# Wider instructions on VectorE and GpSimd, sums kept by an adding DMA, and two fewer native tiles in a three-layer interaction kernel

## The chip, the cores and the metric

The kernel runs on one core of a Trainium2 chip. The metric is the device time of one execution in microseconds (us), as the median of several executions.

## The reference

The input x is (512 rows, 39 fields, 16 columns d). Each of three layers multiplies every field of x with every channel of the layer before, column by column, and contracts the products with a weight matrix (everything is fp32):

```python
h = x
for W, b in layers:                                  # 128 output channels each
    z = jnp.einsum('bfd,bgd->bfgd', x, h)
    cur = relu(jnp.einsum('bfgd,fgl->bld', z, W.reshape(39, Fk, 128)) + b[None, :, None])
    h, direct = cur[:, :64], cur[:, 64:]             # the last layer: direct = cur
out = concatenate(directs, axis=1).sum(-1)           # sum over d: (512, 256)
```

## The kernel before, in words

**Chunks and tiles.** The 16 columns d are 16 chunks. In a chunk a tile is 128 pairs (field, channel) on the partitions by 512 rows: 7 tiles for layer 0 (each pair of fields once), 20 for layer 1, 20 for layer 2. A tile is one product on VectorE, x times h, where h lies in PSUM, and then matmuls on TensorE that add it into the layer's accumulator `acc`.

**Two ways to multiply in fp32.** A *native* tile (N) is one fp32 matmul of z with `wn`; the profile shows it as two records. A *split* tile is rounded by ScalarE to fp32r (`zh`, the high half, line 472), the remainder `zl` is what is left over, and TensorE does three faster matmuls: zh with wh, zl with wh, zh with wl. The remainder is made by GpSimd from z in SBUF (P, line 593), or by VectorE from `zv` in PSUM (V, line 397; for the one small tile of step 17 line 394). `MIX` says for each group of two tiles how many are V, P and N: VV, PP, PN (its first tile P, its second N), V1.

**Order of the work.** A chunk has 24 steps, each a group of two tiles (step 17 has one). `STEPS` writes them out: steps 0 to 9 are layer 1 (groups 0 to 7, 9, 8), steps 10 to 13 are the last four groups of layer 2 of the chunk before (6, 7, 9, 8), steps 14 to 17 are layer 0 of the next chunk, steps 18 to 23 are the first six groups of layer 2. Each engine runs all steps in this order, so each is a queue of its own:

- VectorE: `make` (line 384) for the product of a step, and for a V group the `split` one step later; the small one of step 17 comes after step 19.
- ScalarE: `round_products` (line 472) step by step. Ahead of step 16's rounding stand the three ReLUs of layer 1 (`relu_out`: two copies of h, line 482, and the direct half, line 486), ahead of step 20 the ReLU of layer 2 (`relu_last`, line 493), ahead of step 22 the three ReLUs of layer 0, which make h for the next chunk. `copy_x3` (line 500) follows the rounding of step 17. In the last full chunk, which lacks steps 14 to 17, the ReLUs of layer 1 stand ahead of step 18.
- GpSimd: `split_products` (line 593) for P tiles, one instruction a step, and one addition to `sum01` (line 607, after step 1) and one to `sum2` (line 600, after step 21).
- TensorE: `group` (line 696).
- SyncE issues all loads of x, two chunks ahead (lines 266, 270, 273).

The first chunk's tiles of layers 1 and 2 are native throughout. Iterations 1 to 12 are a loop; 13 to 16 are written out behind it, 16 having only steps 10 to 13 (the last groups of layer 2).

**Buffers.** z and zl share a ring of twelve groups (a product waits for `group_used` twelve groups back), zh has a ring of eight (three tiles for two groups), zv has one place.

```python
STEPS = ([(1, g, 0) for g in ORDER] + [(2, g, -1) for g in ORDER[TAIL:]]
         + [(0, g, 1) for g in range(4)] + [(2, g, 0) for g in ORDER[:TAIL]])
...
if s == (STEP[2, 0] if number and i in (0, D - 1) else A_LAST + LAG[1]):
    relu_out(1, i, ...)
if s == C_LAST + LAG[0] and not (number and i > D - 2):
    relu_out(0, i, ...)
round_products(i, s)
```

Of the kernel before, what the change touches and what calls it, by code (L numbers as in the profile page):

```python
# [37 lines left out]
RING = 12  # L38
HIGHS = 8

# [8 lines left out]
       1: [VV, PN, PP, PN, VV, PN, PP, PN, PN, PS],  # L49
       2: [PP, PN, VV, PN, PP, PN, VV, PN, PN, PS]}  # L50

# [10 lines left out]
A_LAST, B_LAST, C_LAST = STEP[1, ORDER[-1]], STEP[2, ORDER[-1]], STEP[0, 3]  # L62
STEADY = 1
HIGH, WHOLE, LOW = range(3)
assert len(STEPS) % RING == 0 == len(STEPS) % HIGHS

# [51 lines left out]
def zh_at(i, s):  # L118

    slot = (groups_over(i if isinstance(i, int) else STEADY, s) - 1) % HIGHS  # L120
    return slot // 2 * 3 + slot % 2 * 2


SPLIT, NATIVE = {}, {}
for _layer in (0, 1, 2):
    for _t in range(TILES[_layer]):
        _v, _p, _n = MIX[_layer][_t // GROUP]
        assert _v + _p + _n == tiles_of(_layer, _t // GROUP)
        assert _v + _p <= 2 - STEP[_layer, _t // GROUP] % 2
        _to = SPLIT if _t % GROUP < _v + _p else NATIVE  # L130
        _to[_layer, _t] = len(_to)
# [65 lines left out]
def cin_kernel(nc, x3_rows, xr_rows, x_rows, w0a, w0b, w1, w1n, w2, w2n, b, ident_dram, out):  # L197
    with ExitStack() as ctx:
# [15 lines left out]
        zl = sb("zl", [P, RING, GROUP, B], F32R)  # L214
        zh = sb("zh", [P, HIGHS // 2 * 3, B], F32R)
        wh = sb("wh", [P, len(SPLIT), L], F32R)
        wl = sb("wl", [P, len(SPLIT), L], F32R)
        wn = sb("wn", [P, len(NATIVE), L], F32)
        direct01 = sb("direct01", [P, B], F32)
        direct2 = sb("direct2", [P, B], F32)  # L220
        sum01 = sb("sum01", [P, B], F32)
        sum2 = sb("sum2", [P, B], F32)
        bias = sb("bias", [P, 3], F32)
# [6 lines left out]


        stage = xb[1][:].rearrange("p t (a l) -> p (t a) l", l=L)
        x_in = [[sem(f"x_in{k}_{g}") for g in range(5)] for k in range(2)]
# [14 lines left out]

        added01, added2 = sem("added01"), sem("added2")
        blank_ready, cleared, less_ready = sem("blank_ready"), sem("cleared"), sem("less_ready")  # L250
# [103 lines left out]
        def _(dve):  # L354
            def make(i, s, par):

                layer, g, off = STEPS[s]
                v, _, _ = mix(i, s)
                rw, n, slot = P, tiles_of(layer, g), slot_of(i, s)
                over = groups_over(i, s)  # L360
                if layer == 0 and isinstance(i, int) and i < 0 and g == 0:
                    dve.wait_ge(xr_first, 16)
                    dve.wait_ge(x3_ready, 1)
                elif layer == 0:
                    dve.wait_ge(xr_in[g // XLOAD], 16 * (i + 2))
                    if g == 0:
                        dve.wait_ge(x3_ready, i + 2)
                else:

                    nth = (i + off) // 2 if isinstance(i, int) else (i + off - (par + off) % 2) // 2  # L370
                    dve.wait_ge(x_in[(par + off) % 2][g // XLOAD], 16 * (nth + 1))
                    if g == 0:
                        dve.wait_ge(h_ready[layer], 2 * (i + 1))
                if v:
                    if not (isinstance(i, int) and vect_over(i, s) == 1):
                        dve.wait_ge(vect_split, vect_over(i, s) - 1)
                    to = zv[0:rw, 0:n, :]
                else:
                    if not (isinstance(i, int) and over <= RING):
                        dve.wait_ge(group_used, over - RING)  # L380
                    to = z[0:rw, slot, 0:n, :]
                t0 = GROUP * g
                xs = xr if layer == 0 else xb[(par + off) % 2]
                dve.tensor_tensor(to, xs[0:rw, t0:t0 + n, :], h[layer][0:rw, :].unsqueeze(1).to_broadcast([rw, n, B]),  # L384
                                  ALU.mult).then_inc(z_made, 1)

# [14 lines left out]
            def iteration(i, par):  # L401

                split_after = {}
                for s in steps_of(i):
                    make(i, s, par)
                    if mix(i, s)[0]:
                        split_after[s + (1 if s != C_LAST else 0 if isinstance(i, int) and i < 1 else 2)] = s
                    if s in split_after:
                        split(i, split_after.pop(s))
                for s in split_after.values():  # L410
                    split(i, s)


            dve.memset(sum01[:], 0.0).then_inc(cleared, 1)
            dve.memset(sum2[:], 0.0).then_inc(cleared, 1)
            folded, first = stage_at(0, 0), STEP[0, 0]
# [16 lines left out]
            dve.wait_ge(group_used, groups_over(D - 1, A_LAST))  # L433
            dve.wait_ge(added01, D)
            dve.scalar_tensor_tensor(sum01[H:L, :], acc[1][H:L, :], less[H:L, 1:2], sum01[H:L, :],
                                     ALU.max, ALU.add).then_inc(added01, 1)
            dve.wait_ge(group_used, groups_over(D - 1, B_LAST))
            dve.wait_ge(added2, D - 1)
            dve.scalar_tensor_tensor(sum2[:], acc[2][:], less[:, 2:3], sum2[:], ALU.max, ALU.add).then_inc(added2, 1)
            dve.wait_ge(added2, D)  # L440
            dve.wait_ge(group_used, groups_over(D, B_LAST))  # L441
# [10 lines left out]
        def _(act):  # L452
# [21 lines left out]
            def relu_out(layer, i, h_free, group, direct):  # L474

                act.wait_ge(group_used, group)
                if layer == 1:
                    act.wait_ge(added01, i + 1)
                if h_free is not None:
                    act.wait_ge(z_made, h_free)  # L480
                for half in range(2):
                    act.activation(h[layer + 1][half * H:(half + 1) * H, :], acc[layer][0:H, :], ACT.Relu,  # L482
                                   bias=bias[0:H, layer:layer + 1]).then_inc(h_ready[layer + 1], 1)
                if layer == 1 and isinstance(i, int) and i == D - 1:
                    return
                act.activation(direct, acc[layer][H:L, :], ACT.Relu,  # L486
                               bias=bias[H:L, layer:layer + 1]).then_inc(acc_read[layer], 1)

            def relu_last(i):

                act.wait_ge(group_used, groups_over(i, B_LAST))
                act.wait_ge(added2, i)
                act.activation(direct2[:], acc[2][:], ACT.Relu, bias=bias[:, 2:3]).then_inc(acc_read[2], 1)
# [61 lines left out]
        def _(pool):  # L555
# [29 lines left out]
            def split_products(i, s):  # L585

                _, p, _ = mix(i, s)
                rw, slot = P, slot_of(i, s)
                if p == 0:
                    return  # L590
                pool.wait_ge(zh_ready, rounded_over(i, s))
                hi = zh[0:rw, zh_at(i, s):zh_at(i, s) + p, :]
                pool.tensor_tensor(zl[0:rw, slot, 0:p, :], z[0:rw, slot, 0:p, :], hi.bitcast(F32),  # L593
                                   ALU.subtract).then_inc(pool_split, 1)

            def add_last(i):

                pool.wait_ge(acc_read[2], i)
                pool.wait_ge(added2, i)
                pool.tensor_tensor(sum2[:], sum2[:], direct2[:], ALU.add).then_inc(added2, 1)  # L600

            def add_first(i):

                pool.wait_ge(acc_read[1], i + 1)
                pool.wait_ge(acc_read[0], i + 2)
                pool.wait_ge(added01, i + 1)
                pool.tensor_tensor(sum01[:], sum01[:], direct01[:], ALU.add).then_inc(added01, 1)  # L607

            def iteration(i):
                number = isinstance(i, int)  # L610
                for s in steps_of(i):
                    split_products(i, s)
                    if s == 1 and not (number and i < 1):
                        add_first(i - 1)
                    if s == B_LAST + LAG[2] + 1 and not (number and (i < 1 or i == D - 1)):
                        add_last(i)

# [3 lines left out]
            pool.wait_ge(bias_in, 16)  # L621
            pool.wait_ge(cleared, 2)
            pool.tensor_scalar(less[:], bias[:], -1.0, None, ALU.mult).then_inc(less_ready, 1)
# [5 lines left out]
            split_weights(2, W2_ORDER, SPLIT_GROUPS[0] + SPLIT_GROUPS[1])  # L629
            with pool.Fori(0, (D - 4) // 2) as pair:  # L630
                iteration(2 * pair + 1)
# [8 lines left out]
        def _(pe):  # L640
# [83 lines left out]
            pe.wait_ge(ident_in, 16)  # L724
            pe.wait_ge(added01, D + 1)
            for k in range(B // P):
                mm = pe.transpose(acc[1][:, k * L:(k + 1) * L], sum01[:, k * P:(k + 1) * P], ident[:])
            mm.then_inc(turned, 1)
            for n in range(2):
                pe.wait_ge(added2, D + 1 + n)  # L730
                for k in range(half_rows):
# [50 lines left out]
```

## Time and profile before

| | |
|---|---|
| median of 3 runs | 561.61 us (561.34 to 561.96) |
| the profiled execution | 562.05 us, its span 560.3 us |
| TensorE busy | 554.9 us, 99% of the span, granted clock 0.999 |
| VectorE busy | 534.8 us, 95% |
| GpSimd busy | 514.9 us, 92% |
| ScalarE busy | 388.4 us, 69% |
| DMA | 122.41 MB, 218 GB/s over the span |

The profile is of one execution. Busy time is the union of an engine's instructions; two instructions in a row on VectorE, ScalarE or GpSimd overlap by about 0.1 us in the records, so the distance between starts is what one costs in a row of several. The end of a matmul is modelled, so for TensorE too the distances between starts are to be read.

### The profile page before, as it was taken

Reading aid. Unit: us, or ns where it says so; the run is one execution under the profiler, and the core shown is the slowest. Engines: PE = TensorE matmul, PEld = TensorE weight load, DVE = VectorE, ACT = ScalarE, POOL = GpSimd, SP = SyncE. Lnnn points to the kernel's source line nnn. Section 1 sums busy time; section 2 is a strip of 40 time slices with the busy share of each in tenths; the row PEclk is TensorE's granted clock in tenths of the full one; section 3 lists DMA queues with packets and bytes.
Section 4 is the critical chain, followed back from the end, with each engine's and each line's share of the span. In section 5 each row is a group of like instructions: output and inputs, shape, how many; then the busy total and the mean of one; then the engine's idle time right before and its main releaser. Section 6 shows DMA issues by size and latency. Waiting matters only on the chain. (4 is left out here: it accounts for less than half of the span.)

```text
span 560.3 us, 7782 instructions
## 1 busy us (share of the span) xinstructions
PE 554.9 (99%) x2013; PEld 377.5 (67%) x2013; DVE 534.8 (95%) x484; ACT 388.4 (69%) x517; POOL 514.9 (92%) x336
## 2 busy tenths in 40 slices
PE   8999999999999999999999999999999999999997
PEld 3455677777776777777767767676676766767664
DVE  4689999999999999999999999999999999999985
ACT  2355786967769686786967769586786957768552
POOL 2287999999999999999999999999999999999995
PEclk9999999999999999999999999999999999999999
DMA  8996992936739184581927639194582927530001
GB/s 315 425 412 239 425 418 78 369 120 254 271 102 369 53 340 184 191 333 59 366 99 275 249 122 361 47 354 163 212 312 75 368 82 287 220 134 17 2 1 37
DMA packets 21103, 122.41 MB, mean 218 GB/s; under 512 B 2400, under 2 KB 3552, under 8 KB 8928
## 3 DMA queue, kind: packets, MB, share of 16 engines
q1 hardware_dynamic: 21088, 122.24, 57.1%
q8 instruction: 6, 0.10, 0.1%
q14 instruction: 9, 0.07, 0.0%
HBM read 121.70 MB, written 0.52 MB: 218 GB/s over the span
## 5 line engine op out<-in xcount | busy, mean ns | idle before, releaser
L593 POOL TENSOR_TENSOR zl<-z,zh 128x512 fp32r<-128x512 f32 (+1 forms) x273 | 461.5, 1735 | 16.8 <-ACT zh L472 16.6
L384 DVE TENSOR_TENSOR z<-xb,h_in 128x1024 f32<-128x1024 f32 x259 | 304.8, 1214 | 9.2 <-ACT h_in L530 4.1
L472 ACT ACTIVATE zh<-z 128x512 fp32r<-128x512 f32 (+1 forms) x273 | 214.6, 796 | 105.1 <-DVE z L384 93.4
L696 PE MATMUL acc<-zl,wh 128*128 128x512 f32 x531 | 247.1, 521 | 0.1
L696 PE MATMUL acc<-zh,wh 128*128 128x512 f32 x546 | 212.9, 394 | 0.0
L696 PE MATMUL acc<-zh,wl 128*128 128x512 f32 x500 | 196.7, 393 | 0.0
L696 PE MATMUL acc<-z,wn 128*128 128x512 f32 x334 | 170.3, 591 | 0.0
L696 PEld LDWEIGHTS acc<-zh,wh 128*128 128x128 f32 x546 | 102.8, 188 | 57.6 <-issue 31.7
L696 PEld LDWEIGHTS acc<-zl,wh 128*128 128x128 f32 x531 | 99.3, 188 | 56.5 <-issue 33.4
L472 ACT ACTIVATE zh<-zv 128x1024 fp32r<-128x1024 f32 (+1 forms) x91 | 87.2, 958 | 38.8 <-DVE zv L384 37.7
L696 PEld LDWEIGHTS acc<-zh,wl 128*128 128x128 f32 x500 | 93.7, 187 | 22.7 <-issue 0.5
L397 DVE TENSOR_TENSOR zl<-zv,zh 128x1024 fp32r<-128x1024 f32 x76 | 93.0, 1224 | 0.4
L384 DVE TENSOR_TENSOR zv<-xb,h_in 128x1024 f32<-128x1024 f32 x61 | 74.7, 1224 | 0.6
L696 PEld LDWEIGHTS acc<-z,wn 128*128 128x128 f32 x334 | 62.8, 188 | 14.1
L384 DVE TENSOR_TENSOR z<-xr,x3p 128x1024 f32<-128x1024 f32 (+1 forms) x34 | 40.6, 1198 | 3.6 <-DMA xr<-in_xr_rows 3.5
L482 ACT ACTIVATE h_in<-acc,bias 64x512 f32<-64x512 f32 x62 | 40.1, 646 | 1.2
L696 PE MATMUL acc<-z,xb 128*128 128x512 f32 (+2 forms) x78 | 35.2, 600 | 0.5 <-DVE xb L420 0.2
L580 POOL TENSOR_TENSOR wl<-xb,wh 128x128 fp32r<-128x128 f32 (+1 forms) x23 | 12.5, 578 | 21.5 <-ACT wh L460 21.4
L384 DVE TENSOR_TENSOR zv<-xr,x3p 128x1024 f32<-128x1024 f32 (+1 forms) x30 | 28.7, 956 | 0.2 <-DMA xr<-in_xr_rows 0.2
L696 PEld LDWEIGHTS acc<-z,xb 128*128 128x128 f32 (+2 forms) x78 | 14.2, 189 | 20.8 <-issue 19.7
L486 ACT ACTIVATE direct<-acc,bias 64x512 f32<-64x512 f32 x30 | 20.6, 685 | 0.7
L607 POOL TENSOR_TENSOR sum<-sum,direct 128x512 f32<-128x512 f32 x15 | 19.7, 1311 | 0.0
(36 smaller groups left out, 85.9 us busy)
## 6 DMA issues: line engine op xcount, KB each, us to landing
xb<-in_x_rows SPq DMA_DIRECT2D x80, 1024.0 KB, 5.0
xr<-in_xr_rows SPq DMA_DIRECT2D x15, 1024.0 KB, 5.3
xr<-in_xr_rows SPq DMA_DIRECT2D x16, 768.0 KB, 4.5
x<-in_x_rows SPq DMA_DIRECT2D x16, 256.0 KB, 3.5
xb<-in_w SPq DMA_DIRECT2D x2, 768.0 KB, 12.4
xr<-in_xr_rows SPq DMA_DIRECT2D x2, 512.0 KB, 5.2
xb<-in_w SPq DMA_DIRECT2D x2, 512.0 KB, 10.3
xb<-in_w0a SPq DMA_DIRECT2D x1, 448.0 KB, 5.0
```

The costliest lines, as they stand in the source:

```text
L384: dve.tensor_tensor(to, xs[0:rw, t0:t0 + n, :], h[layer][0:rw, :].unsqueeze(1).to_broadcast([rw, n, B]), ALU.mult).then_inc(z_made, 1)
L397: dve.tensor_tensor(zl[0:rw, slot, :, :], zv[0:rw, :, :], zh[0:rw, zh_at(i, s):zh_at(i, s) + 2, :].bitcast(F32), ALU.subtract).then_inc(ve ...
L472: act.activation(zh[0:rw, zh_at(i, s):zh_at(i, s) + k, :], src, ACT.Copy).then_inc(zh_ready, 1)
L482: act.activation(h[layer + 1][half * H:(half + 1) * H, :], acc[layer][0:H, :], ACT.Relu, bias=bias[0:H, layer:layer + 1]).then_inc(h_ready ...
L486: act.activation(direct, acc[layer][H:L, :], ACT.Relu, bias=bias[H:L, layer:layer + 1]).then_inc(acc_read[layer], 1)
L580: pool.tensor_tensor(wl[:, at:at + many, :], stage[:, s0:s0 + many, :], wh[:, at:at + many, :].bitcast(F32), ALU.subtract).then_inc(w_spli ...
L593: pool.tensor_tensor(zl[0:rw, slot, 0:p, :], z[0:rw, slot, 0:p, :], hi.bitcast(F32), ALU.subtract).then_inc(pool_split, 1)
L607: pool.tensor_tensor(sum01[:], sum01[:], direct01[:], ALU.add).then_inc(added01, 1)
L696: mm = pe.matmul(into[:], w, zz, start=first and m == 0, stop=last and m == len(parts) - 1)
```

## The change

- `MIX` of layer 2: groups 3 and 7 go from PN to PP, so that nine tiles a chunk are native and not eleven.
- From iteration 1 on VectorE makes the products of steps 1 and 2, 5 and 6, 15 and 16, 18 and 19, 21 and 22 with one instruction each, of four tiles (`TOGETHER`); its count of products goes up by two at its end. A V group's split, due one step later, comes behind the wide product.
- GpSimd makes the low halves of steps 6 and 7, 8 and 9, 12 and 13, 18 and 19 with one instruction each, of three tiles (`SPLIT_TOGETHER`), when both groups are rounded.
- The two additions a chunk on GpSimd go. At step 1, ahead of that step's split, GpSimd issues one DMA that adds `direct` (both, 128 partitions x 4 KB) onto `sums`; ScalarE waits for the DMA of the same iteration before it writes the direct halves of layer 1 anew.
- The ring of rounded halves has six groups of two tiles each and not eight in twelve tiles; its size stays twelve tiles.

```diff
-HIGHS = 8
+HIGHS = 6
...
-       2: [PP, PN, VV, PN, PP, PN, VV, PN, PN, PS]}
+       2: [PP, PN, VV, PP, PP, PN, VV, PP, PN, PS]}
...
+TOGETHER = (1, 5, 15, 18, 21)
+SPLIT_TOGETHER = (6, 8, 12, 18)
...
-            def make(i, s, par):
+            def make(i, s, par, many=1):
...
-                over = groups_over(i, s)
+                over = groups_over(i, s + many - 1)
+                if many > 1:
+                    n = many * GROUP
...
-                    dve.wait_ge(x_in[(par + off) % 2][g // XLOAD], 16 * (nth + 1))
+                    for q in range(g // XLOAD, (g + many - 1) // XLOAD + 1):
+                        dve.wait_ge(x_in[(par + off) % 2][q], 16 * (nth + 1))
...
-                    to = z[0:rw, slot, 0:n, :]
+                    to = z_rows[0:rw, GROUP * slot:GROUP * slot + n, :]
...
-                                  ALU.mult).then_inc(z_made, 1)
+                                  ALU.mult).then_inc(z_made, many)
...
-                    make(i, s, par)
+                    both = not (isinstance(i, int) and i < 1)
+                    if both and s in TOGETHER:
+                        make(i, s, par, 2)
+                    elif not (both and s - 1 in TOGETHER):
+                        make(i, s, par)
...
-                if layer == 1:
-                    act.wait_ge(added01, i + 1)
+                if layer == 1 and not (isinstance(i, int) and i < 1):
+                    act.wait_ge(summed, 16 * i)
...
-                if p == 0:
+                slot, many = slot_of(i, s), 1
+                if p == 0 or s in SPLIT_TOGETHER:
                     return
+                if s - 1 in SPLIT_TOGETHER:
+                    p, slot, many = p + GROUP, slot - 1, 2
                 pool.wait_ge(zh_ready, rounded_over(i, s))
+                at = zh_at(i, s - many + 1)
+                pool.tensor_tensor(zl_rows[:, GROUP * slot:GROUP * slot + p, :], z_rows[:, GROUP * slot:GROUP * slot + p, :],
+                                   zh[:, at:at + p, :].bitcast(F32), ALU.subtract).then_inc(pool_split, many)
...
-                pool.tensor_tensor(sum2[:], sum2[:], direct2[:], ALU.add).then_inc(added2, 1)
...
-                pool.tensor_tensor(sum01[:], sum01[:], direct01[:], ALU.add).then_inc(added01, 1)
...
+                    due = s == 1 and not (number and i < 1)
+                    if due:
+                        pool.wait_ge(acc_read[0], i + 1)
+                        pool.wait_ge(acc_read[1], i)
+                        if number and i == 1:
+                            pool.wait_ge(added01, 1)
+                            pool.wait_ge(added2, 1)
+                        else:
+                            pool.wait_ge(acc_read[2], i - 1)
+                            pool.wait_ge(summed, 16 * (i - 1))
                     split_products(i, s)
+                    if due:
+                        pool.dma_start(sums[:], direct[:], accum_op=ALU.add).then_inc(summed, 16)
```

## Rows read from the trace of the kernel before

**Rows 1.** The page: span, and busy time of the engines (us, share, instructions).

```profile
span 560.3 us, 7782 instructions
PE 554.9 (99%) x2013; PEld 377.5 (67%) x2013; DVE 534.8 (95%) x484; ACT 388.4 (69%) x517; POOL 514.9 (92%) x336
```

**Rows 2.** Windows: one chunk of the loop, one behind it; busy us, clock, DMA.

```profile
281.09:314.58 33.49, 33.49 (x128) 23.67 (x127) 33.39 (x31) 24.86 (x32) 32.85 (x21) 1.00 0.58 220
...
482.33:516.12 33.79, 33.79 (x129) 23.75 (x128) 33.50 (x31) 24.34 (x31) 32.83 (x21) 1.00 0.26 94
```

**Rows 3.** Timeline of TensorE: start, us, instruction (native group, split group).

```profile
250.46 0.40 PE L696 MATMUL acc<-zh,wh 128*128 128x512 f32 x1
250.69 0.39 PE L696 MATMUL acc<-zh,wl 128*128 128x512 f32 x1
250.93 1.02 PE L696 MATMUL acc<-z,wn 128*128 128x512 f32 x2
251.38 0.80 PE L696 MATMUL acc<-zl,wh 128*128 128x512 f32 x1
252.02 0.40 PE L696 MATMUL acc<-zh,wh 128*128 128x512 f32 x1
...
252.94 0.62 PE L696 MATMUL acc<-zl,wh 128*128 128x512 f32 x2
253.41 0.40 PE L696 MATMUL acc<-zh,wh 128*128 128x512 f32 x1
```

**Rows 4.** Groups by line and shape: busy us, mean ns of one, idle before.

```profile
L384 DVE TENSOR_TENSOR z<-xb,h_in 128x1024 f32<-128x1024 f32 x259 | 304.8, 1214 | 9.2 <-ACT h_in L530 4.1 <-issue 2.2 <-DMA xb<-in_x_rows 1.3
L593 POOL TENSOR_TENSOR zl<-z,zh 128x1024 fp32r<-128x1024 f32 x106 | 255.1, 2413 | 14.1 <-ACT zh L472 13.9
...
L593 POOL TENSOR_TENSOR zl<-z,zh 128x512 fp32r<-128x512 f32 x167 | 213.8, 1306 | 2.7 <-ACT zh L472 2.7
...
L607 POOL TENSOR_TENSOR sum<-sum,direct 128x512 f32<-128x512 f32 x15 | 19.7, 1311 | 0.0
```

**Rows 5.** Timeline of VectorE, step 14 of iteration 7 to step 0 of 8.

```profile
265.78 1.22 DVE L384 TENSOR_TENSOR zv<-xr,x3p 128x1024 f32<-128x1024 f32 x1
266.91 1.22 DVE L384 TENSOR_TENSOR z<-xr,x3p 128x1024 f32<-128x1024 f32 x1
268.10 1.23 DVE L397 TENSOR_TENSOR zl<-zv,zh 128x1024 fp32r<-128x1024 f32 x1
...
270.37 0.69 DVE L384 TENSOR_TENSOR zv<-xr,x3p 128x512 f32<-128x512 f32 x1
270.97 2.35 DVE L384 TENSOR_TENSOR z<-xb,h_in 128x1024 f32<-128x1024 f32 x2
273.34 0.68 DVE L394 TENSOR_TENSOR zh<-zv,zh 32x512 fp32r<-32x512 f32 x1
274.06 1.23 DVE L384 TENSOR_TENSOR zv<-xb,h_in 128x1024 f32<-128x1024 f32 x1
275.32 1.22 DVE L384 TENSOR_TENSOR z<-xb,h_in 128x1024 f32<-128x1024 f32 x1
...
279.85 1.22 DVE L384 TENSOR_TENSOR zv<-xb,h_in 128x1024 f32<-128x1024 f32 x1
```

**Rows 6.** Timeline of ScalarE in the same stretch.

```profile
268.16 0.63 ACT L472 ACTIVATE zh<-z 128x512 fp32r<-128x512 f32 x1
268.82 1.32 ACT L482 ACTIVATE h_in<-acc,bias 64x512 f32<-64x512 f32 x2
...
271.96 0.60 ACT L472 ACTIVATE zh<-zv 128x512 fp32r<-128x512 f32 x1
...
276.58 0.64 ACT L472 ACTIVATE zh<-z 128x512 fp32r<-128x512 f32 x1 [0.23 <-DVE z L384]
277.12 1.31 ACT L482 ACTIVATE h_in<-acc,bias 64x512 f32<-64x512 f32 x2
```

**Rows 7.** Timeline of SyncE's queue: one issue of a load.

```profile
271.22 0.33 SPq L270 DMA_DIRECT2D xr<-in_xr_rows  x1
```

**Rows 8.** The last full chunk and the end: VectorE and ScalarE's timeline, the last chain.

```profile
536.73 2.35 DVE L384 TENSOR_TENSOR z<-xb,h_in 128x1024 f32<-128x1024 f32 x2 [2.17 <-issue]
...
535.32 1.33 ACT L482 ACTIVATE h_in<-acc,bias 64x512 f32<-64x512 f32 x2
...
541.64 13.88 PE acc L696 x50
```

More of the change, by code:

```diff
@@ L120, in zh_at @@
     slot = (groups_over(i if isinstance(i, int) else STEADY, s) - 1) % HIGHS
-    return slot // 2 * 3 + slot % 2 * 2
+    return GROUP * slot
 SPLIT, NATIVE = {}, {}
@@ L128 @@
         assert _v + _p + _n == tiles_of(_layer, _t // GROUP)
-        assert _v + _p <= 2 - STEP[_layer, _t // GROUP] % 2
         _to = SPLIT if _t % GROUP < _v + _p else NATIVE
@@ L214, in cin_kernel @@
         zl = sb("zl", [P, RING, GROUP, B], F32R)
-        zh = sb("zh", [P, HIGHS // 2 * 3, B], F32R)
+        zh = sb("zh", [P, HIGHS * GROUP, B], F32R)
         wh = sb("wh", [P, len(SPLIT), L], F32R)
@@ L218, in cin_kernel @@
         wn = sb("wn", [P, len(NATIVE), L], F32)
[L219 to L222, printed above, removed]
+        direct = sb("direct", [P, 2, B], F32)
+        sums = sb("sums", [P, 2, B], F32)
+        direct01, direct2, sum01, sum2 = direct[:, 0, :], direct[:, 1, :], sums[:, 0, :], sums[:, 1, :]
         bias = sb("bias", [P, 3], F32)
@@ L229, in cin_kernel @@
         zv = pb("zv", [P, 2, B])
+        z_rows = z[:].rearrange("p s k b -> p (s k) b")
+        zl_rows = zl[:].rearrange("p s k b -> p (s k) b")
         stage = xb[1][:].rearrange("p t (a l) -> p (t a) l", l=L)
@@ L247, in cin_kernel @@
         acc_read = {n: sem(f"acc{n}_read") for n in (0, 1, 2)}
-        added01, added2 = sem("added01"), sem("added2")
+        added01, added2, summed = sem("added01"), sem("added2"), sem("summed")
         blank_ready, cleared, less_ready = sem("blank_ready"), sem("cleared"), sem("less_ready")
@@ L359, in make @@
                 rw, n, slot = P, tiles_of(layer, g), slot_of(i, s)
-                over = groups_over(i, s)
+                over = groups_over(i, s + many - 1)
+                if many > 1:
+                    assert slot + many <= RING and n == GROUP == tiles_of(layer, g + 1) and STEPS[s + 1] == (layer, g + 1, off)
+                    assert mix(i, s)[0] == mix(i, s + 1)[0] == 0
+                    n = many * GROUP
                 if layer == 0 and isinstance(i, int) and i < 0 and g == 0:
@@ L364, in make @@
                 elif layer == 0:
-                    dve.wait_ge(xr_in[g // XLOAD], 16 * (i + 2))
+                    for q in range(g // XLOAD, (g + many - 1) // XLOAD + 1):
+                        dve.wait_ge(xr_in[q], 16 * (i + 2))
                     if g == 0:
@@ L370, in make @@
                     nth = (i + off) // 2 if isinstance(i, int) else (i + off - (par + off) % 2) // 2
-                    dve.wait_ge(x_in[(par + off) % 2][g // XLOAD], 16 * (nth + 1))
+                    for q in range(g // XLOAD, (g + many - 1) // XLOAD + 1):
+                        dve.wait_ge(x_in[(par + off) % 2][q], 16 * (nth + 1))
                     if g == 0:
@@ L411, in iteration @@
                     split(i, s)
-            dve.memset(sum01[:], 0.0).then_inc(cleared, 1)
-            dve.memset(sum2[:], 0.0).then_inc(cleared, 1)
+            dve.memset(sums[:], 0.0).then_inc(cleared, 1)
             folded, first = stage_at(0, 0), STEP[0, 0]
@@ L433, in _ @@
             dve.wait_ge(group_used, groups_over(D - 1, A_LAST))
-            dve.wait_ge(added01, D)
+            dve.wait_ge(summed, 16 * (D - 1))
             dve.scalar_tensor_tensor(sum01[H:L, :], acc[1][H:L, :], less[H:L, 1:2], sum01[H:L, :],
@@ L437, in _ @@
             dve.wait_ge(group_used, groups_over(D - 1, B_LAST))
-            dve.wait_ge(added2, D - 1)
             dve.scalar_tensor_tensor(sum2[:], acc[2][:], less[:, 2:3], sum2[:], ALU.max, ALU.add).then_inc(added2, 1)
-            dve.wait_ge(added2, D)
+            dve.wait_ge(added2, 2)
             dve.wait_ge(group_used, groups_over(D, B_LAST))
@@ L491, in relu_last @@
                 act.wait_ge(group_used, groups_over(i, B_LAST))
-                act.wait_ge(added2, i)
+                act.wait_ge(summed, 16 * i)
                 act.activation(direct2[:], acc[2][:], ACT.Relu, bias=bias[:, 2:3]).then_inc(acc_read[2], 1)
@@ L587, in split_products @@
                 _, p, _ = mix(i, s)
-                rw, slot = P, slot_of(i, s)
-                if p == 0:
+                slot, many = slot_of(i, s), 1
+                if p == 0 or s in SPLIT_TOGETHER:
                     return
+                if s - 1 in SPLIT_TOGETHER:
+                    assert mix(i, s - 1) == PP and slot > 0
+                    p, slot, many = p + GROUP, slot - 1, 2
                 pool.wait_ge(zh_ready, rounded_over(i, s))
[L592 to L599, printed above, removed]
-                pool.tensor_tensor(sum2[:], sum2[:], direct2[:], ALU.add).then_inc(added2, 1)
[L602 to L606, printed above, removed]
-                pool.tensor_tensor(sum01[:], sum01[:], direct01[:], ALU.add).then_inc(added01, 1)
+                at = zh_at(i, s - many + 1)
+                pool.tensor_tensor(zl_rows[:, GROUP * slot:GROUP * slot + p, :], z_rows[:, GROUP * slot:GROUP * slot + p, :],
+                                   zh[:, at:at + p, :].bitcast(F32), ALU.subtract).then_inc(pool_split, many)
             def iteration(i):
@@ L611, in iteration @@
                 for s in steps_of(i):
+                    due = s == 1 and not (number and i < 1)
[8 more added lines that the diff above has]
+                            pool.wait_ge(summed, 16 * (i - 1))
                     split_products(i, s)
[L613 to L616, printed above, removed]
+                    if due:
+                        pool.dma_start(sums[:], direct[:], accum_op=ALU.add).then_inc(summed, 16)
             pool.memset(direct2[:], 0.0).then_inc(blank_ready, 1)
@@ L621, in _ @@
             pool.wait_ge(bias_in, 16)
-            pool.wait_ge(cleared, 2)
+            pool.wait_ge(cleared, 1)
             pool.tensor_scalar(less[:], bias[:], -1.0, None, ALU.mult).then_inc(less_ready, 1)
@@ L629, in _ @@
             split_weights(2, W2_ORDER, SPLIT_GROUPS[0] + SPLIT_GROUPS[1])
-            with pool.Fori(0, (D - 4) // 2) as pair:
+            iteration(1)
+            iteration(2)
+            with pool.Fori(1, (D - 4) // 2) as pair:
                 iteration(2 * pair + 1)
@@ L724, in _ @@
             pe.wait_ge(ident_in, 16)
-            pe.wait_ge(added01, D + 1)
+            pe.wait_ge(added01, 2)
             for k in range(B // P):
@@ L729, in _ @@
             for n in range(2):
-                pe.wait_ge(added2, D + 1 + n)
+                pe.wait_ge(added2, 3 + n)
                 for k in range(half_rows):
```

## The prediction

> **What bounds the kernel now.** I read the page's span and engine totals first: TensorE is busy all but 5 us of the span [rows 1]. A share of busy time says nothing of slack, so I cut out one chunk of the loop, from the end of VectorE's first product in it to the same point a chunk later [rows 2]. That is 33.49 us; TensorE is busy in all of it at the full granted clock, VectorE in 33.39, GpSimd in 32.85, ScalarE in 24.86. Three engines are full and equally fast, so the pace is theirs together, and a gain on one is worth nothing unless the others follow. The chunks written out behind the loop take 33.79 [rows 2], and at the very end the chain of waits runs product, rounding, split, and then 13.88 us of matmuls [rows 8].
>
> **TensorE.** A group with one native tile takes 252.02 - 250.46 = 1.56 us from its first matmul to the next group's, one with two split tiles 253.41 - 252.02 = 1.39 [rows 3]. Two layer-2 groups change from the first kind to the second: 2 x 0.17 = 0.34 us a chunk, 15 chunks, 5.1 us. TensorE alone would need 33.15 us a chunk.
>
> **VectorE, its work.** A product of two tiles lasts 1.21 us [rows 4], but back to back one starts every 1.13 (270.97 to 273.32 holds two, less the 0.08 they overlap) [rows 5]. A V1 product of 512 elements lasts 0.69, one of 1024 1.22, so each 512 cost 0.53 and a second 1024 costs 1.07 [rows 5]. A wide product is then 2.20 us for 2.26, and five save 0.3 us a chunk. Four splits moreover now come behind a wide product, when their rounding is long done; today the split at 268.10 starts 1.19 after the product ahead of it and not 1.13 [rows 5], so 4 x 0.06 more are won. By its work alone VectorE would need 33.49 - 0.5 = 33.0 us. Three waits against that, in the order of the steps:
>
> - Steps 15 to 20. Today the product of step 15 ends at 268.13; ScalarE then does, without a pause, its rounding, the three ReLUs of layer 1 (which stand in its program ahead of step 16), the rounding of step 16 and that of step 17, which ends at 272.56, 4.43 us behind that product [rows 6]. Nothing of it is changed. VectorE meanwhile has a split, product 16, product 17, products 18 and 19, and reaches the split of step 17 at 273.34, 5.2 us behind [rows 5]: no wait. In the new order products 15 and 16 end together, and from there it has only the split 1.14, product 17 0.60 and the wide product 2.20, 3.94 in all. It must wait 0.5. From the end of product 14 (267.00) to that of product 20 (275.29) are 8.29 us now [rows 5]; then it is 2.20 (wide) + 4.43 (ScalarE) + 0.03 + 0.70 (split of step 17) + 1.25 (product 20, which waits for that split) = 8.61. A loss of 0.32.
> - Steps 20 to the next chunk's 0. The ReLUs of layer 0, which make the next chunk's h, stand behind the rounding of step 21. Today that is one tile, started at 276.58, and the ReLUs follow at 277.12 to 278.43; VectorE needs them at 279.85 [rows 5, 6]. After, step 21 is made together with 22, 2.32 behind product 20 (1.26 + 1.07), and its rounding is two tiles, 1.08: 2.32 + 1.08 + 1.31 + 0.04 + 1.23 = 5.98 to the end of product 0, where 5.78 are spent now (275.29 to 281.07) [rows 5, 6]. A loss of 0.20, though the splits and products between cost less.
> - Steps 0 to 3 and 4 to 7 have no such wait and gain 0.12 each.
>
> Net: 0.32 + 0.20 - 0.24 = +0.28 us a chunk, a pace of 33.77. Twelve chunks in the loop and two behind it give +3.8; in the last chunk steps 14 to 17 do not exist, and it only gains 0.3. So **+3.5 us** up to product 13 of the last full chunk. The 0.34 of TensorE becomes idle time.
>
> **GpSimd.** Splits of one and of two tiles last 1.306 and 2.413 [rows 4]: 1.11 a tile and 0.2 for each instruction, of which 0.15 remains at their pace. Removed: two additions of 1.31 (their twin in line 600 has the same mean) [rows 4]; added: two tiles, 2.2; four instructions fewer, 0.6; and the issue of the adding DMA, which no row prices. From below 0.33, an issue by SyncE [rows 7]; from above 1.3, the addition it replaces [rows 4], with no hard reason against more, as GpSimd here works in software. I take 1.2, nearest the GpSimd row. GpSimd needs 32.85 - 2.5 + 2.2 - 0.6 + 1.2 = 33.15, under the new pace; it becomes the bound above 1.8. The Trainium skill (DMA: Bandwidth & Descriptors, Latency and other measured facts) puts the first byte of a GpSimd DMA at about 1 us against 0.6 from the hardware queues; by that page GpSimd would need 32.95 and the sum would not move. The transfer itself, 512 KB a chunk, is issued at step 1 and awaited by ScalarE at step 16, fifteen steps of 1.4 us (33.49 / 24) later, and the DMA engines, which move 220 GB/s at a 0.58 share, have room [rows 2]. Free; without that cover it would be a few us a chunk, ahead of the h of layer 2. The fifteen issues queue ahead of the split of step 2.
>
> What GpSimd's change costs is latency. A split of three tiles takes 3.5 us, starts only when the second group is rounded, and the first group waits for all of it. TensorE's lead over that grows: behind the end of product 7 come the rounding 0.7, some 0.6 until GpSimd is free, two wide splits 7.0, TensorE's 0.8 for the low halves of group 8 (an estimate from 0.04 to their start [rows 8] and the 0.62 of two such matmuls [rows 3], and a tenth to report) and 1.56 for group 9: 10.7 to its end, while product 13 ends 8.0 behind product 7 (six products and a split, 7 x 1.13 and 0.06). Group 9 thus ends 2.6 behind product 13 instead of 0.8. In the loop nothing waits for it.
>
> **The end.** In the last full chunk something does: h of layer 2 needs group 9, and with steps 14 to 17 gone nothing lies between. Today the ReLUs start at 535.32, as soon as ScalarE is free, and VectorE stands for 2.17 us until 536.73 [rows 8]. After, they start 2.6 behind product 13 (not 0.7), and both products are made at once at 6.0 behind it where the second is ready at 4.5 now: **+1.5**. From there 16.4 us pass to TensorE's last group now (539.08 to the end of the 13.88 at 555.51) [rows 8]. After, counted from the wide product: rounding 1.8, then GpSimd back to back 3.5, 2.4, 2.4, 1.25, 2.4, 3.5, that is 17.1, then 0.8 and 1.56: 19.5. **+3.0.** The rest of the tail is unchanged. What is won back: TensorE's small stalls there, already in these sums.
>
> **Six groups of rounded halves.** A rounding may start once the group six before is used. At the new pace the nearest case is step 10: by the same chain as for group 9 group 4 has then been used for about 0.2 us, an estimate. Costs nothing at an issue of 1.2, some tenths a chunk above it. The ring of twelve stays, and VectorE, which has no idle time in a chunk of the loop, doesn't wait for it now [rows 2]. The layer-2 weights of two more tiles are split under the first chunk, 0.5 us, free. One wait more stands at wide products, for a second part of x that landed a chunk ago; free.
>
> **Sum.** 562.05 (the profiled execution, 0.44 over the median of the runs, its span 560.3) + 3.5 + 1.5 + 3.0 = 570.05, so by the median 569.6. I say 569.5.
>
> **Rivals.**
> - *TensorE sets the pace.* If ScalarE's two chains don't hold VectorE (a wide product shorter than 2.2, or roundings that overlap more), a chunk is 33.15: 562.05 - 5.1, less 0.5 for the stalls behind the loop, plus 1.0 once for the longer lead that the three-tile splits want, 557.4, or 557 by the median. For it: the work of all three engines fits in 33.15. Against: 4.43 and the ReLUs' place are rows, not estimates. It decides if the wait at step 17 is below 0.1 us. 0.20.
> - *The issue binds GpSimd.* At 2.5 us GpSimd needs 34.45, 0.96 a chunk over now: some 576, and the six groups bind with it. For it: no row shows such an issue. 0.10.
> - *A draw in the loop.* The two losses come out half as large (the pipelining of the tenths is the least sure): pace 33.5, and the end costs 1 to 3: 562 to 565. 0.12, of it 0.05 within 0.2%.
> - The forecast: 565 to 573. 0.58.
>
> **Numbers.** A measurement of this kernel tells 0.2%, 1.1 us, from no change. Faster 0.20, same 0.05, slower 0.75. The range reaches from the middle of the first rival to beyond the forecast, 557 to 575: it leaves out half of the faster case and the dear issue. The likeliest case's own range is 565 to 573.
>
> **What would show it.** Right: a chunk of 33.7 to 33.9 in the windows; VectorE's line 394 waiting about 0.5 us for ScalarE's rounding in every chunk; product 0 starting at the end of the second ReLU; TensorE idle some 0.5 us a chunk; the last full chunk with a wait of 3.5 to 4 us at product 18. Wrong: a chunk of 33.2 with TensorE full (first rival), or GpSimd without a gap and an issue above 1.8 us.

## The result, and the profile after

The changed kernel takes 574.67 us as the median (573.67 to 575.09) and the kernel before 561.48: a ratio of 1.0229, with a 95% interval of 1.0216 to 1.0242. It is slower by 13 us. The forecast was slower too, by 8; the measured time lies above the 565 to 573 us of the forecast case.

First the windows of the changed kernel, cut at the ends of product 0 as in [rows 2]: the first two chunks after the start, one chunk of the loop, and two stretches near the end. The columns are again busy us of TensorE, its weight loads, VectorE, ScalarE and GpSimd, then TensorE's clock, DMA share and GB/s.

```profile
46.50:83.05 36.55, 33.09 (x118) 21.66 (x117) 33.24 (x26) 24.43 (x31) 29.46 (x13) 1.00 0.87 337
83.05:116.92 33.87, 33.77 (x130) 23.80 (x129) 33.15 (x26) 25.36 (x33) 32.84 (x15) 1.00 0.73 249
...
320.24:354.14 33.90, 33.77 (x130) 23.84 (x129) 33.16 (x26) 25.39 (x33) 32.93 (x16) 1.00 0.70 238
...
552.00:554.00 2.00, 0.46 (x1) 0.46 (x2) 2.00 (x3) 1.75 (x3) 2.00 (x2) 0.88 0.00 0
554.00:556.00 2.00, 2.00 (x5) 1.36 (x5) 2.00 (x2) 1.49 (x2) 2.00 (x2) 0.50 0.00 0
```

A chunk of the loop takes 33.89 us and not 33.49, and now no engine fills it: VectorE is idle for 0.74 of it, GpSimd for 0.97. TensorE shows 0.13 idle; as the ends of its matmuls are modelled, such a row doesn't measure its gaps well. The first chunk is 2.7 us longer than the others, with the DMA engines at 337 GB/s. Near the end TensorE stands, and runs at 0.50 of its clock afterwards.

The timeline of VectorE over the steps that [rows 5] show:

```profile
270.39 1.22 DVE L392 TENSOR_TENSOR zv<-xr,x3p 128x1024 f32<-128x1024 f32 x1
271.52 2.28 DVE L392 TENSOR_TENSOR z<-xr,x3p 128x2048 f32<-128x2048 f32 x1
273.72 1.22 DVE L405 TENSOR_TENSOR zl<-zv,zh 128x1024 fp32r<-128x1024 f32 x1
274.97 0.70 DVE L392 TENSOR_TENSOR zv<-xr,x3p 128x512 f32<-128x512 f32 x1
276.07 2.29 DVE L392 TENSOR_TENSOR z<-xb,h_in 128x2048 f32<-128x2048 f32 x1 [0.41 <-ACT h_in L492]
278.39 0.68 DVE L402 TENSOR_TENSOR zh<-zv,zh 32x512 fp32r<-32x512 f32 x1
279.11 1.23 DVE L392 TENSOR_TENSOR zv<-xb,h_in 128x1024 f32<-128x1024 f32 x1
...
285.12 1.23 DVE L392 TENSOR_TENSOR zv<-xb,h_in 128x1024 f32<-128x1024 f32 x1 [0.20 <-ACT h_in L492]
```

And ScalarE's in the same stretch, answering to [rows 6]:

```profile
271.64 1.03 ACT L482 ACTIVATE zh<-zv 128x1024 fp32r<-128x1024 f32 x1 [0.51 <-DVE zv L392]
273.83 0.63 ACT L482 ACTIVATE zh<-z 128x512 fp32r<-128x512 f32 x1 [1.16 <-DVE z L392]
274.49 1.33 ACT L492 ACTIVATE h_in<-acc,bias 64x512 f32<-64x512 f32 x2
...
277.63 0.60 ACT L482 ACTIVATE zh<-zv 128x512 fp32r<-128x512 f32 x1
...
282.69 1.06 ACT L482 ACTIVATE zh<-z 128x1024 fp32r<-128x1024 f32 x1 [0.85 <-DVE z L392]
283.66 1.30 ACT L492 ACTIVATE h_in<-acc,bias 64x512 f32<-64x512 f32 x2
```

Both tables show the same picture twice. ScalarE stands 1.16 us until the wide product of steps 15 and 16 ends, rounds step 15, and only then makes h of layer 2 (to 275.82). VectorE needs that h at 275.67 at the latest for products 18 and 19, and idles 0.41 us before it starts them at 276.07. Again ScalarE stands 0.85 us for the wide product of 21 and 22, and the next product 0 waits 0.20 us for h of layer 1. The count that others wait for goes up only when the whole wide product is done, so its first half comes as late as its second, and here something urgent stands behind that first half.

Where the 13.03 us to TensorE's last group (555.51 to 568.54) came from, by the ends of products in both traces: +2.2 at product 8 of iteration 1; +5.6 over the rest up to iteration 15, that is 0.40 a chunk in the loop and 0.3 a chunk behind it; -0.4 in iteration 15 up to product 13; +1.7 up to the end of products 18 and 19 there; +3.9 from there to the last group.

### The profile page after: what moved, and what is told of

It reads as the page before. It is cut to its first block, busy times and chain, and to the rows that moved or that the text cites. A ratio compares the mean times of both kernels' runs of the same rounds, so it can differ in the third digit from the quotient of the medians.

```text
span 573.3 us, 7697 instructions
## 1 busy us (share of the span) xinstructions
PE 560.4 (98%) x2044; PEld 381.3 (67%) x2044; DVE 530.8 (93%) x409; ACT 396.7 (69%) x517; POOL 518.1 (90%) x261
## 4 chain that ended last, share of the span: by engine, by line
POOL 30%; PE 26%; issue 21%; DVE 14%; ACT 6%; DMA 1%; DVEq 1%; SPq 0%; POOLq 0%; ACTq 0%
POOL zl L606 29%; PE acc L706 25%; DVE z L392 11%; ACT h_in L492 4%; ACT zh L482 2%; POOL sums L624 2%; DVE zv L392 1%; DMA xr<-in_xr_rows 1%; DVE zl L405 1%; PE acc L716 0%; DVE zh L402 0%; DVEq L388 0%; POOLq L604 0%; ACTq L480 0%; DVEq L384 0%
## 5 line engine op out<-in xcount | busy, mean ns | idle before, releaser
L606 POOL TENSOR_TENSOR zl<-z,zh 128x512 fp32r<-128x512 f32 (+2 forms) x212 | 490.7, 2457 | 24.6 <-ACT zh L482 23.4
L392 DVE TENSOR_TENSOR z<-xb,h_in 128x1024 f32<-128x1024 f32 (+1 forms) x199 | 300.8, 1534 | 18.8 <-ACT h_in L492 6.7
L482 ACT ACTIVATE zh<-z 128x1024 fp32r<-128x1024 f32 (+1 forms) x273 | 224.6, 844 | 111.8 <-DVE z L392 104.1
L706 PE MATMUL acc<-zh,wh 128*128 128x512 f32 x577 | 225.1, 394 | 0.0
L706 PE MATMUL acc<-zh,wl 128*128 128x512 f32 x531 | 208.5, 393 | 0.0
L706 PE MATMUL acc<-z,wn 128*128 128x512 f32 x272 | 139.4, 594 | 0.0
L706 PEld LDWEIGHTS acc<-z,wn 128*128 128x128 f32 x272 | 51.4, 189 | 11.8
L392 DVE TENSOR_TENSOR z<-xr,x3p 128x2048 f32<-128x2048 f32 (+2 forms) x20 | 38.6, 1933 | 3.8 <-DMA xr<-in_xr_rows 3.7
L590 POOL TENSOR_TENSOR wl<-xb,wh 128x256 fp32r<-128x256 f32 (+1 forms) x23 | 13.0, 598 | 21.4 <-ACT wh L470 21.2
L624 POOL DMA_DIRECT2D sums<-direct x15 | 13.0, 866 | 0.0
```

Of the source, the lines that this page charges most:

```text
L482: act.activation(zh[0:rw, zh_at(i, s):zh_at(i, s) + k, :], src, ACT.Copy).then_inc(zh_ready, 1)
L590: pool.tensor_tensor(wl[:, at:at + many, :], stage[:, s0:s0 + many, :], wh[:, at:at + many, :].bitcast(F32), ALU.subtract).then_inc(w_spli ...
L606: pool.tensor_tensor(zl_rows[:, GROUP * slot:GROUP * slot + p, :], z_rows[:, GROUP * slot:GROUP * slot + p, :], zh[:, at:at + p, :].bitcas ...
L624: pool.dma_start(sums[:], direct[:], accum_op=ALU.add).then_inc(summed, 16)
L706: mm = pe.matmul(into[:], w, zz, start=first and m == 0, stop=last and m == len(parts) - 1)
```

## The experiments

Twelve kernels ran. "Chunk" is the distance between the ends of product 0 in the loop, from each run's trace. A ratio is to the kernel before, run again beside each of them; its median was 561.1 to 562.0 us, so where two runs lie close their ratios are to be compared.

**ReLUs first (relu_early).** One constant of the changed kernel puts layer 1's ReLUs ahead of step 15.

```diff
-LAG = {0: 5, 1: 7, 2: 7}
+LAG = {0: 5, 1: 6, 2: 7}
```

> The changed kernel with one thing moved: the three ReLUs of layer 1 stand ahead of the rounding of step 15 and not of step 16. My theory: in the changed kernel the wide product of steps 18 and 19 waits 0.41 us a chunk for h of layer 2, because ScalarE has to sit idle until the wide product of steps 15 and 16 ends, rounds step 15 and only then makes h. With the ReLUs first they fit into that idle time, the wait goes, and a chunk of the loop falls from 33.88 to about 33.5 us: 569 us. Rival, the longer splits of GpSimd or the six groups of rounded halves set the pace: a chunk stays at 33.9 and the time within 1 us of 574.7.

Measured 568.23 us, a ratio of 1.0116 (1.0094 to 1.0139), chunk 33.50. It took back 0.4 us a chunk without touching VectorE, GpSimd or a buffer, so that wait was ScalarE's order and nothing else.

**Two wide products (wide_1_5).** `TOGETHER = (1, 5)`.

> The changed kernel with only two wide products a chunk (steps 1 and 2, 5 and 6); those of 15 and 16, 18 and 19, 21 and 22 are made singly again. My theory: these three cost the pace and the two left gain 0.12 us each, so a chunk is 33.49 - 0.24 = 33.25 us and the time 574.7 - 14 x 0.63 = 566, still over the kernel before because of the start and the end. Rival, GpSimd's three-tile splits or the six groups set the pace: a chunk stays near 33.9 and the time near 574.

Measured 566.42 us, 1.0083 (1.0066 to 1.01). The total is as expected, the chunk is not: 33.52 where I had 33.25. ScalarE's timeline of this run shows a second bound, hidden in the changed kernel behind the first (steps 15 and 21, then the ReLUs of layer 0):

```profile
270.52 0.63 ACT L482 ACTIVATE zh<-z 128x512 fp32r<-128x512 f32 x1 [0.32 <-PE acc L706]
...
279.25 1.06 ACT L482 ACTIVATE zh<-z 128x1024 fp32r<-128x1024 f32 x1 [0.52 <-PE acc L706]
280.80 1.33 ACT L492 ACTIVATE h_in<-acc,bias 64x512 f32<-64x512 f32 x2 [0.48 <-PE acc L706]
```

Two roundings wait for a group of the ring of six to be used, and a ReLU waits for layer 0's accumulator: TensorE is late. Either the three-tile splits or the ring could be the reason. That the total came out as expected is luck: the loop gave 14 x 0.37 = 5.2 us of the 8.8 I had. By the ends of products and of the last group in both traces another 1.9 us came behind product 19 of the last full chunk, where TensorE's clock stayed at 1.00 in this trace.

**Single splits (splits_single).** The changed kernel with `SPLIT_TOGETHER = ()`.

> The changed kernel with GpSimd splitting every step for itself (no three-tile splits), wide products kept. My theory: the loop is VectorE's and ScalarE's, so a chunk stays at 33.8 to 33.9 us, while the end gets 3 to 5 us shorter, since group 9 of the last full chunk and the last groups are no longer held by three-tile splits: 570 to 571.5 us. Rival, these splits set the pace: a chunk falls to 33.5 or less and the time below 568.

Measured 570.86 us, 1.0164 (1.0145 to 1.0183), chunk 33.89. With five wide products the three-tile splits cost nothing in the loop and 3.8 us outside it (3.1 between the two traces). The clock has a part in that: in this trace it stayed at 1.00 to the last group, in the changed kernel's it did not (last section). VectorE's stand before product 18 of the last full chunk shrank only from 3.91 to 3.28 us; most of the gain lies behind it.

**The first sum later (first_dma_late).** What made product 8 of iteration 1 wait is told by VectorE's timeline of the changed kernel:

```profile
55.31 1.21 DVE L392 TENSOR_TENSOR z<-xb,h_in 128x1024 f32<-128x1024 f32 x1
59.09 2.35 DVE L392 TENSOR_TENSOR z<-xb,h_in 128x1024 f32<-128x1024 f32 x2 [2.57 <-DMA xb<-in_x_rows]
```

```diff
-                    due = s == 1 and not (number and i < 1)
+                    due = s == (9 if number and i == 1 else 1) and not (number and i < 1)
```

> The changed kernel with the first adding DMA, that of iteration 1, issued at step 9 and not at step 1; all later ones unchanged. My theory: that DMA is in flight together with the load of x for groups 8 and 9 of iteration 1, which then lands 7.5 us after its issue instead of 4.8, and VectorE stands for 2.6 us; issued later it costs nothing, and the time falls by 2 to 2.5 us to about 572.3, the loop unchanged at 33.88. Rival, the load is late for another reason (weights, its own issue): no difference.

Measured 580.43 us, 1.0337 (1.032 to 1.0355): 5.8 us slower, where I expected 2.4 faster. Half of the theory held: the load landed 4.8 us after its issue and product 8 no longer waited. But the DMA met the next loads, and ScalarE's timeline shows where its cover ended:

```profile
74.91 1.33 ACT L492 ACTIVATE h_in<-acc,bias 64x512 f32<-64x512 f32 x2 [7.10 <-DMA sums<-direct]
```

It was issued at 63.6 and landed at 74.9, 11.3 us later; step 16's ReLUs, seven steps behind instead of fifteen, needed it at 67.8.

**The first sum on GpSimd (first_add_pool).** Iteration 1's sum is an addition; fourteen DMAs remain. The rest of the edit adapts the waits.

```diff
...
-                    if due:
+                    if due and number and i == 1:
+                        pool.tensor_tensor(sum01[:], sum01[:], direct01[:], ALU.add).then_inc(added01, 1)
+                    elif due:
                         pool.dma_start(sums[:], direct[:], accum_op=ALU.add).then_inc(summed, 16)
...
```

> The changed kernel, but the sum due in iteration 1 is one addition on GpSimd (the direct halves of layers 0 and 1 alone; those of layer 2 are still blank then); the fourteen later sums stay DMAs. The two iterations at the head of ScalarE's loop are written out for it. Moving the first DMA to step 9 took away the wait for x at product 8 and put a wait of 7.1 us for the DMA in its place, as it landed 11.3 us after its issue. My theory: the stretch from 50 to 75 us is full of loads of x that are caught up on, and any adding DMA in it costs; without one the 2.6 us at product 8 go, nothing comes instead, and the time is 572 to 572.5. Rival, x is late for itself: product 8 still waits, and the time stays at 574.7.

Measured 573.06 us, 1.0192 (1.0175 to 1.0209). The wait at product 8 is gone (57.93 to 59.06, one product). Of 2.6 us 1.6 came back by the medians and 2.1 by the ratios (each with an interval of about 1 us to either side). The profiled run began iteration 1 1.4 us later than the changed kernel's, so its trace does not settle whether something is still missing.

**The paying parts together (mix_best).** That kernel with `TOGETHER = (1, 5)` and `SPLIT_TOGETHER = ()`.

> As the run before, with the two wide products that pay (steps 1 and 2, 5 and 6) and no three-tile splits; nine native tiles. In the run with these two wide products ScalarE waited for TensorE 0.3 to 0.5 us at three places of a chunk (rounding of steps 15 and 21, ReLUs of layer 0): TensorE ran late behind the three-tile splits and the ring of six groups passed that on, and a chunk took 33.52 and not 33.25. My theory: without these splits a chunk is 33.3 to 33.4 us, the last full chunk loses its wait of 3.8 us, and the time is 558.5 to 560, faster than both. Rival, GpSimd (27 tiles at 1.11, 18 instructions at 0.15, the DMA's issue 0.6: 33.3) or the ring holds a chunk at 33.5 or more: 561 to 563.

Measured 559.84 us, 0.9966 (0.9952 to 0.9979): faster than the changed kernel, and than the kernel before by 0.3%. A chunk of its loop:

```profile
312.50:345.73 33.23, 33.22 (x129) 23.78 (x128) 33.13 (x29) 25.48 (x33) 33.23 (x21) 1.00 0.67 230
```

The 33.25 that wide_1_5 missed is reached with the ring of six as it was, once the three-tile splits are gone (the first sum, the other difference to wide_1_5, left the chunk at 33.89 in first_add_pool). So these splits made TensorE late there. That the ring only passed it on is argued: no run has them with a longer ring. GpSimd now has no idle time.

**The adding DMA alone (before_dma).** The kernel before, mix, ring and instruction sizes as they were.

> The kernel before with one part of the change: the sums are kept by the adding DMA (all fifteen); mix, ring of eight, single products and single splits as before. My theory: a chunk stays at 33.49 us, GpSimd gets 1.9 us of room in it, and the one cost is the wait for x in iteration 1, so 562 to 564. Rival, the DMA is dear in every chunk (contention with the loads of x, or with GpSimd): a chunk over 33.6 and the time over 565.

Measured 563.53 us, 1.0033 (1.002 to 1.0046), chunk 33.48:

```profile
282.29:315.77 33.48, 33.48 (x127) 23.62 (x126) 33.38 (x31) 24.86 (x32) 31.31 (x20) 1.00 0.66 234
```

In the loop the DMA is free and gives GpSimd 1.54 us of room against [rows 2], where I had 1.9; its one cost is the start, 1.5 to 2 us.

**The ring of six alone (before_six).** The kernel before with `HIGHS = 6` and places for two tiles a group.

> The kernel before with one part of the change: the rounded halves in a ring of six groups of two tiles, nothing else. My theory: with the lead of 6 us of the kernel before a rounding starts two groups clear of the ring's bound, so no difference, 561 to 562. Rival, the shorter ring costs by itself: a chunk over 33.6 and the time over 563.

Measured 562.05 us, 1.0004 (0.9995 to 1.0014), chunk 33.48. No difference.

**A third wide product: 15 (best_15), 21 (best_21), 18 (best_18_split6).** All in mix_best; the last also has `SPLIT_TOGETHER = (6,)`.

> The kernel of the run mix_best (a chunk of 33.24 us, paced by VectorE, with GpSimd and TensorE at 33.3) with a third wide product, steps 15 and 16. My theory, the start of layer 1's ReLUs is tied to the end of step 15's product: from product 14 to 20 it becomes 2.2 + 4.43 + 0.03 + 0.7 + 1.25 = 8.6 us and not 8.3, so a chunk is 33.55 and the time 559.8 + 4 = 563.5 to 564.5. Rival, a wide product is a gain wherever it stands: 559 to 560.

> The kernel of the run mix_best with a third wide product, steps 21 and 22 (and that of 15 single). My theory: the ReLUs that make the next chunk's h stand behind the rounding of step 21, which waits for both products: 6.0 us from product 20 to product 0 and not 5.8, a chunk of 33.45 and 562 to 563.5 us. Rival: 559 to 560.

> The kernel of the run mix_best with a third wide product where no ReLU stands behind its first half (steps 18 and 19), and one three-tile split (steps 6 and 7), which gives GpSimd 0.15 us a chunk. My theory: VectorE at 33.18, GpSimd at 33.15, TensorE at 33.2: a chunk of 33.2 and 558.5 to 559.8 us. Rival, the three-tile split holds TensorE back again: 560 or more.

Measured: best_15 570.28 us, 1.0152 (1.0137 to 1.0167), chunk 34.06; best_21 563.37, 1.0033 (1.002 to 1.0045), chunk 33.44; best_18_split6 559.14, 0.996 (0.9947 to 0.9972), chunk 33.17. Step 21 costs 0.20 a chunk, as expected. Step 15 costs 0.82, not 0.3, and the time came out 6 us above what I expected. VectorE's timeline shows both of its waits:

```profile
275.04 2.35 DVE L392 TENSOR_TENSOR z<-xb,h_in 128x1024 f32<-128x1024 f32 x2 [0.34 <-ACT h_in L494]
...
280.92 1.22 DVE L405 TENSOR_TENSOR zl<-zv,zh 128x1024 fp32r<-128x1024 f32 x1 [0.29 <-ACT zh L482]
```

ScalarE, late since step 15, rounds step 20 so late that its split waits as well. In the changed kernel the wide product 21 and 22 stands before that split and covers this; two of its parts hide each other's price. best_18_split6 is the fastest kernel here, though its interval overlaps that of mix_best.

**Room without a taker (eleven_wide).** before_dma with `TOGETHER = (1, 5)`.

> The kernel of the run before_dma (eleven native tiles, ring of eight, adding DMA, 563.5 us) with the two wide products that pay (steps 1 and 2, 5 and 6) and nothing else. My theory: TensorE needs 33.49 us a chunk with eleven native tiles, so VectorE's 0.25 us only lengthen its lead, and a chunk stays at 33.49; the lead takes up the start's wait for x: 562 to 563.5. Rival, VectorE alone set the pace before: a chunk of 33.25 and 560 or less.

Measured 562.42 us, 1.0007 (0.9997 to 1.0016), 1.1 below before_dma. Its products came every 33.23 us for a while, yet TensorE used them every 33.49 (from the first group of iteration 2 to that of 13, 368.48 us for eleven chunks); the lead, from a product's end to its use, grew from 5.3 to 7.5 us, and from iteration 10 on the products too came every 33.5. With eleven native tiles TensorE is a bound of its own.

## Why the prediction was right or wrong

- *Sign and mechanism.* Right: no engine but the order of ScalarE sets the new pace in the loop. The first rival, TensorE at 33.15, needed the two waits to be absent; relu_early, best_15 and best_21 show them. My sign for it was badly chosen: "if the wait at step 17 is below 0.1 us" is what the trace shows, and yet the rival did not come, as the wait stands elsewhere. The other two, a dear issue and a draw, did not occur: the issue delays the next split by 0.62 us, where I took 1.2 and two rows bounded it by 0.33 and 1.3.
- *TensorE.* I had 33.15 for it alone. A chunk of best_18_split6 takes 33.17, so it needs no more than that; VectorE has no wait in that chunk either, so no run shows TensorE's own figure more closely.
- *Steps 15 to 20.* The stretch from product 14 to 20 became 8.73 us, for 8.61. The place was wrong. I named the split of step 17, waiting for its rounding. That rounding came as worked out: it ends at 278.23, 4.43 behind the wide product (273.80). The wait is one instruction earlier, the wide product of 18 and 19 for h of layer 2: it starts at 276.07 and ends at 278.36, 0.13 behind the rounding, so that the split waits for nothing but the product ahead of it. These 0.13 are the difference to 8.61. I had the ReLUs in the chain and did not ask who waits for them. Product 17, which follows the split on whose place it depends, starts 1.25 behind it and not 1.14; that shortens VectorE's wait (0.41 for 0.5) and costs nothing.
- *Steps 20 to 0.* 6.01 us for 5.98, with the wait where it was named. *Steps 0 to 7*: 4.45 each, as worked out.
- *Sum of the loop.* +0.40 a chunk for +0.28: 14 chunks make 1.6 us of the miss. (14 x 0.28 is 3.9 and not the 3.8 of my sum.)
- *GpSimd's latency.* In the loop "nothing waits for it" held in the changed kernel (splits_single has the same chunk) and only there: wide_1_5 against mix_best shows 0.28 a chunk for it.
- *The DMA's transfer.* Wrong, and the largest miss: I had it as free, and it cost +2.2 us at the start. I set its cover by the loop's 220 GB/s and looked for who waits for the DMA; the cost fell on a load that shared the engines with it, in a stretch at 337 GB/s that the loop's row does not describe. 562.05 + 8.0 + 2.2 + 1.6 is 573.9, of 575.09 for the profiled execution.
- *The end.* Products 18 and 19 of the last full chunk: +1.7 for +1.5. To the last split 17.0 us for 17.1 (the terms that I listed give 17.25); to the last group 20.3 for 19.5. The difference of 0.8 is by my estimate the clock, below.
- *Six groups.* Right for the changed kernel: from 200 to 450 us of its trace no rounding waits for TensorE. In before_six two do in that stretch, 1.0 us in all, and its chunk is no longer for it. With two wide products it is no longer so: in wide_1_5 23 roundings of that stretch wait, 8.8 us in all. "Some tenths above an issue of 1.2" was not tried, nor a ring of eight under the change.

## What to carry to other kernels

One wide instruction in place of two saves its fixed cost (here 0.06 us of 2.26) and delays the first half by the length of the second: look for what another engine does between the halves, above all for work behind the first half's consumer in that engine's own order. List for each step everything it waits for, not the one thing the change is about. A DMA's cover is to be checked in every stretch where it runs, against the transfers beside it as well as against its own reader.

## What the runs showed of the hardware

The adding DMA, 128 partitions of 4 KB, engine GpSimd, stands behind the split of step 1 (only its waits stand ahead): its record lasts 0.87 us and the next split starts 0.62 us after the record's start. Landing took 4.5 us as the median of fifteen, but 8.1 and 11.3 us where loads of x filled the engines; a 1024 KB load beside it took 7.5 us instead of 4.8. The Trainium skill (DMA: Bandwidth & Descriptors, Issuing engines are not separate DMA queues) says that transfers of all engines run on the same 16 DMA engines and interleave; these rows agree.

After 2.5 us without a matmul TensorE came back at half of its clock (the row of 554 to 556 us above; 1.2 GHz). Its chain at the end of the changed kernel:

```profile
550.01 3.49 POOL zl L606
553.54 15.00 PE acc L706 x52
```

Fifty-two matmuls take 15.00 us there, while in [rows 8] fifty take 13.88. Between 553.5 and 557.4 I count 1.6 us lost, of which some 0.9 reached the end (the last split would have allowed 567.6 and it was 568.5); an estimate from the ends of its groups. The four executions of the changed kernel agree with it in size: the one at a mean granted clock of 1.000 took 573.67 us, the three at 0.992 to 0.997 took 574.51 to 575.09. In splits_single, where TensorE stood for 0.98 us in that stretch, the clock stayed at 1.00. The stand of 1.95 us behind product 8 of iteration 1 left it at 1.00 in the changed kernel's trace; in those of relu_early (1.92 us) and wide_1_5 (1.96 us) it was 0.50 for 3.4 us afterwards.
